# Maxima rows directly under the stacked rows, contractions over 72 and 75 rows, and ones by DMA

**Profiler page.** How to read it: one execution, slowest core, us unless ns; L and a number is a source line. 1 busy time by engine, 2 the same in 40 slices (tenths; PEclk the granted TensorE clock), 3 DMA queues, 4 the chain that set the end, 5 groups by cost and what they waited for, 6 DMA issues and landing times.

```text
span 495.0 us, 7854 instructions
## 1 busy us (share of the span) xinstructions
PE 387.6 (78%) x2912; PEld 204.3 (41%) x2928; DVE 303.8 (61%) x677; ACT 269.8 (55%) x379; POOL 204.3 (41%) x216
## 2 busy tenths in 40 slices
PE   4268794784797867998788797989789869888787
PEld 2134352442333424444434352545444435645355
DVE  4254949859977895797466761887334657281431
ACT  6863532364244324765664465555777769656642
POOL 5145657447339742364333524341633554010110
PEclk9987978788759777999998897999999999999979
DMA  6457230012211120120122003300120213100001
GB/s 193 115 158 263 55 99 1 13 36 67 64 60 44 33 93 4 34 65 1 49 84 65 1 4 98 97 5 12 37 66 17 68 50 100 38 1 26 1 0 42
DMA packets 36737, 27.96 MB, mean 56 GB/s; under 512 B 12495, under 2 KB 35727, under 8 KB 36444
## 3 DMA queue, kind: packets, MB, share of 16 engines
q1 hardware_dynamic: 36700, 27.47, 18.5%
HBM read 5.53 MB, written 1.05 MB: 13 GB/s over the span
## 4 chain that ended last, share of the span: by engine, by line
PE 46%; DVE 20%; ACT 15%; DMA 7%; issue 5%; POOL 5%; SPq 2%; ACTq 0%; DVEq 0%; POOLq 0%
PE ps_o L881 11%; PE ps_v L822 8%; ACT e L601 6%; DVE negm L707 6%; DMA q_flat<-m_tr 5%; PE ps_e L848 4%; DVE hat L661 4%; PE ps_v L828 2%; PE ps_e L857 2%; PE ps_e L906 2%; PE ps_e L854 2%; SPq L425 2%; PE ps_e L855 2%; DVE e L684 2%; ACT rot L566 2%
## 5 line engine op out<-in xcount | busy, mean ns | idle before, releaser
L601 ACT ACTIVATE e<-ps_e 77x1024 f32<-77x1024 f32 (+2 forms) x192 | 148.1, 807 | 116.9 <-PE ps_e L851 56.6
L707 DVE TENSOR_REDUCE negm<-ps_v 128x6 f32<-128x462 f32 (+5 forms) x272 | 156.4, 615 | 78.0 <-PE ps_v L828 42.7
L881 PE MATMUL ps_o<-e,v_st 77*32 77x512 f32 (+4 forms) x768 | 87.4, 528 | 9.4 <-POOL e L526 6.4
L822 PE MATMUL ps_v<-k_flat,q_flat 96*128 96x512 bf16 (+3 forms) x256 | 65.6, 327 | 12.9 <-DVE negm L707 11.3
L519 POOL TENSOR_TENSOR e<-e,weight_t 77x1024 f32<-77x1024 f32 x25 | 61.3, 2468 | 26.4 <-ACT e L601 26.2
L848 PE MATMUL ps_e<-q_flat,k_flat 128*128 128x384 bf16 (+3 forms) x240 | 55.2, 304 | 2.9 <-ACT e L601 2.2
L526 POOL TENSOR_SCALAR_AFFINE_SELECT e<-e 128x256 f32<-128x256 f32 x64 | 26.0, 408 | 69.1 <-ACT e L601 69.0
L364 POOL TENSOR_TENSOR rot<-rot,tab 128x512 f32<-128x512 f32 (+1 forms) x28 | 28.0, 1020 | 58.1 <-ACT rot L566 58.1
L497 POOL TENSOR_TENSOR rstd<-var,minus_half 128x4 f32<-128x4 f32 x16 | 16.3, 1018 | 73.8 <-DVE var L655 73.8
L828 PE MATMUL ps_v<-causal,ident 128*128 128x128 bf16 (+2 forms) x176 | 46.2, 262 | 0.0
L822 PEld LDWEIGHTS ps_v<-k_flat,q_flat 96*128 96x128 bf16 x256 | 23.9, 105 | 50.9 <-DVE negm L707 31.4
(11 more groups left out here) (110 smaller groups left out, 553.1 us busy)
## 6 DMA issues: line engine op xcount, KB each, us to landing
q_flat<-q SPq DMA_DIRECT2D x108, 128.0 KB
k_flat<-k SPq DMA_DIRECT2D x36, 128.0 KB
kc_flat<-kc SPq DMA_DIRECT2D x72, 19.2 KB
w<-in_weights SPq DMA_DIRECT2D x1, 1088.0 KB, 5.5
h_tr<-in_x_t SPq DMA_DIRECT2D x4, 256.0 KB, 2.8
resb<-in_x SPq DMA_DIRECT2D x4, 256.0 KB, 5.6
tab<-in_rope SPq DMA_DIRECT2D x1, 1024.0 KB, 8.4
out<-res SPq DMA_DIRECT2D x4, 256.0 KB, 2.3
```

The source lines that it names most:

```text
L601: act.activation(e[0:keys, place % 2, 2 * u:2 * u + 2, 0:cols], ps_e[0:keys, E_AT[at] % E_RING, :, 0:cols], ACT.Exp).then_inc(e_done, 1)
L707: dve.tensor_reduce(negm[n % RING][:, t, h:h + heads], src[:, 0:heads * keys].rearrange("p (h k) -> p h k", h=heads), AX_X, ALU.max, negat ...
L822: ins = pe.matmul(dst[:, m * keys:(m + 1) * keys], queries[0:M_ROW, h + m, t * P:(t + 1) * P], rhs, start=(m == 0 and a != LAYER0), stop=( ...
L881: ins = pe.matmul(ps_o[32 * j:32 * j + 32, S - cols:S], v_st[n % RING][0:keys, at_v:at_v + 32], e[0:keys, place % 2, j, 0:cols], start=fir ...
```

**Timings so far.**

| what | before |
|---|---|
| median of 3 runs | 495.57 us (495.24 to 498.53) |
| the profiled execution's own time | 496.77 us |
| its span in the trace | 495.0 us |
| mean granted TensorE clock | 0.91 |
| TensorE busy (matmul) | 387.6 us, 78% |
| VectorE, ScalarE, GpSimd busy | 303.8, 269.8, 204.3 us |
| chain that ended last | PE 46%, DVE 20%, ACT 15%, DMA 7% |

**Task.**

```python
# layer 0
scores = einsum('bhqd,bhkd->bhqk', qh, kh) / scale
scores = where(mask == 0, -1e9, scores)
m = max(scores, axis=-1, keepdims=True)
e = exp(scores - m) * mask
x = layernorm((e / (sum(e) + 1e-9)) @ vh @ Wo.T + bo + q)
# layer 1: rotary embedding on q and k
x = x + softmax(causal(q @ k.T)) @ v @ sa_wo + sa_bo
x = x + softmax(q @ kc.T) @ vc @ ca_wo + ca_bo
x = x + gelu(layernorm(x) @ fc1_w + fc1_b) @ fc2_w + fc2_b
```

**Patch.** The maxima go to rows 72 to 74, directly under the stacked rows, and the three rows of ones beside them are brought by DMA from a small tile that VectorE sets. The first pass contracts over 72 rows (96 before), the second over 75 (128 before). All eight fills go, and with them the waits of SyncE on them.

```diff
-M_ROW = 96
-REST_ROW = 64
+M_ROW = STACK
+K_ROWS = STACK + PARTS
...
-        fill = sb("fill", [P, 2])
+        ones16 = sb("ones16", [PARTS * H, S], BF16)
...
         @block.sync
-            sp.wait_ge(kc_set, Q_RING)
-            sp.wait_ge(qk_set, 1)
+            sp.wait_ge(ones_set, 1)
+            for stacked in kc_st:
+                sp.dma_start(stacked[M_ROW:K_ROWS], ones16[:, 0:SK]).then_inc(kc_ones_in, 16)
...
                 if kind == "q_parts":
-                    if n < Q_RING:
-                        sp.wait_ge(qk_set, n + 1)
-                    elif k == 0:
+                    if n >= Q_RING and k == 0:
...
                 if kind == "k_stack":
-                    if k_fills(n) == 1:
-                        sp.wait_ge(qk_set, Q_RING + RING)
-                    else:
+                    if k_fills(n) > 1:
...
                 if kind == "turn_max":
...
                         sp.dma_start(w[:, W_FIRST:N_W], weights[:, W_FIRST:N_W]).then_inc(rest_in, 16)
+                        for stacked in k_st:
+                            sp.dma_start(stacked[M_ROW:K_ROWS], ones16[:]).then_inc(k_ones_in, 16)
...
         @block.scalar
-            act.wait_ge(fill_set, 2)
-            to_fill = [(q, 0) for q in q_flat] + [(k, 1) for k in k_flat]
...
-            later_fills = {("kc_parts", 0): 1, ("q_parts", 1): 3}
-            fill_next()
...
-                        for _ in range(later_fills.get((kind, n), 0)):
-                            fill_next()
...
         @block.vector
-            dve.memset(fill[:, 0:1], 0.0).then_inc(fill_set, 1)
-            dve.memset(fill[:, 1:2], ONES_PAIR).then_inc(fill_set, 1)
-            for stacked in kc_flat:
-                dve.memset(rest_words(stacked), ONES_PAIR).then_inc(kc_set, 1)
+            dve.memset(ones16[:], 1.0).then_inc(ones_set, 1)
...
         @block.tensor
                 if kind == "score":
-                            rhs = k_st[n % RING][0:M_ROW, h + m, 0:keys]
+                            rhs = k_st[n % RING][0:STACK, h + m, 0:keys]
...
-                            rhs = kc_st[n % Q_RING][0:M_ROW, h + m, :]
-                        ins = pe.matmul(dst[:, m * keys:(m + 1) * keys], queries[0:M_ROW, h + m, t * P:(t + 1) * P],
+                            rhs = kc_st[n % Q_RING][0:STACK, h + m, :]
+                        ins = pe.matmul(dst[:, m * keys:(m + 1) * keys], queries[0:STACK, h + m, t * P:(t + 1) * P],
...
                 if kind == "exp":
+                        if n == 0:
+                            pe.wait_ge(kc_ones_in, 16 * Q_RING)
+                        if n == SELF * B:
+                            pe.wait_ge(k_ones_in, 16 * RING)
...
-                            ins = pe.matmul(dst, k_st[n % RING][:, h, kt * P:(kt + 1) * P], queries[:, h, kt * P:S],
+                            ins = pe.matmul(dst, k_st[n % RING][0:K_ROWS, h, kt * P:(kt + 1) * P], queries[0:K_ROWS, h, kt * P:S],
...
-                            pe.matmul(dst, kc_st[n % Q_RING][:, h, :], queries[:, h, :], start=True, stop=False)
+                            pe.matmul(dst, kc_st[n % Q_RING][0:K_ROWS, h, :], queries[0:K_ROWS, h, :], start=True, stop=False)
...
-                            ins = pe.matmul(pair[0:SK, jj, :], kc_st[n % Q_RING][:, h, :], queries[:, h, :],
+                            ins = pe.matmul(pair[0:SK, jj, :], kc_st[n % Q_RING][0:K_ROWS, h, :], queries[0:K_ROWS, h, :],
```

More of the change, by code:

```diff
@@ L55 @@
 NEVER = -3.0e38
-ONES_PAIR = float(np.array([0x3F803F80], np.uint32).view(np.float32)[0])
 SCALE = float(np.float32(1.0) / np.sqrt(np.float32(HD)))
@@ L313, in build @@
         started = sb("started", [P, 2])
-        fill = sb("fill", [P, 2])
+        ones16 = sb("ones16", [PARTS * H, S], BF16)
         first_in, tab_in, masks_in, rows_in, rest_in = (sem(f"{n}_in") for n in ("first", "tab", "masks", "rows", "rest"))
         inputs_in, x_in = sems(B, "inputs_in"), sems(B, "x_in")
-        fill_set, kc_set, m_set, qk_set, masks_set = (sem(f"{n}_set") for n in ("fill", "kc", "m", "qk", "masks"))
+        ones_set, m_set, masks_set = (sem(f"{n}_set") for n in ("ones", "m", "masks"))
+        kc_ones_in, k_ones_in = sem("kc_ones_in"), sem("k_ones_in")
         pool_set, idents_set, v_set = (sem(f"{n}_set") for n in ("pool", "idents", "v"))
@@ L395, in build @@
         block = stack.enter_context(nc.Block())
-        def rest_words(stacked):
-            return stacked[REST_ROW:P].bitcast(F32)
         @block.sync
@@ L631, in linked @@
                 dve.wait_ge(dve_done, links[0])
-            dve.memset(fill[:, 0:1], 0.0).then_inc(fill_set, 1)
-            dve.memset(fill[:, 1:2], ONES_PAIR).then_inc(fill_set, 1)
-            for stacked in kc_flat:
-                dve.memset(rest_words(stacked), ONES_PAIR).then_inc(kc_set, 1)
+            dve.memset(ones16[:], 1.0).then_inc(ones_set, 1)
             dve.memset(started[:], 0.0).then_inc(m_set, 1)
-            dve.memset(bias16_t[REST_ROW:P], 0.0).then_inc(m_set, 1)
+            dve.memset(bias16_t[P // 2:P], 0.0).then_inc(m_set, 1)
             for ring in m_all:
```

**After the run.** Slower: a run takes 6.1% more time than it did.

| | before | after |
|---|---|---|
| median time | 496.1 us (495.2 to 498.5, 4 runs) | 527.2 us (526.1 to 537.8, 4 runs) |
| ratio | | 1.061, 95% interval 1.056 to 1.066 |
| span of the profiled execution | 495.0 us | 525.8 us |
| mean granted TensorE clock | 0.91 | 0.83 |
| TensorE busy (matmul) | 387.6 us | 429.0 us |

The kernel became 6.1% slower. A kernel's medians are of all its runs and stand with their range; a ratio leaves disturbed runs out, and where none is given there were too few others.

A forecast was written before the change was run, and what follows sets the result against it. The prediction took SyncE's queue of stacking transfers to bound the start, where most of the change acts. It summed 495.57 us less 0.65 us to 494.9 us, with a range of 491.5 to 497.8 us.

The forecast's parts named there:

- The queue bounds the start: At the start, SyncE's queue needs item 1's key split at 29.28 and starts the key transfers at 29.93; gain 0.65 us.
- The added transfers are cheap: At the start, three transfers of ones should fit a queue gap; two more delay item 2's queries by some 0.6 us.
- Fewer rows don't shorten a matmul or a weight load: On TensorE, weight loads of 96 and 128 rows take 105 and 99 ns, so fewer rows should save nothing.
- Everything behind the start keeps its order: After the start, little of the 0.65 us gain can grow and some may be lost in slack; sum 494.9 us.
- The strongest slower case: On TensorE, fewer busy rows are granted less clock, 0.88 from 0.91: about 8 us more, 503 us; chance 0.07 for slower.

**Why the prediction was wrong.**

The main cause of the 31 us is the granted TensorE clock, which fell from a mean of 0.91 to 0.83 above all because the second pass contracts over 75 rows instead of 128. With the start and the fills of before and only the rows and the place of the maxima changed, the kernel took 531.8 us, as much as the whole change (527.2); with 128 rows put back in the second pass it took 501.3 us; with 128 rows put back only in the last cross-attention's second pass, 512.0 us (502.6 to 519.4). The first pass kept its 72 rows in all three. The rows taken away multiplied zeros by ones and gave no part of the result, yet they held the clock.

Point by point:

- *The queue bounds the start, so of 18 us of fills 0.65 us can be gained.* The reading was right: without fills the queue was as busy as before and the keys of item 1 went out without a gap. The 0.65 us did not come, because ScalarE's 1.28 us table load, hidden ahead of the first fill before, now followed TensorE's first result. The first maxima left at 36.80 us instead of 36.46 (35.82 to 36.46 in all seven kernels traced with the old start).
- *The added transfers are cheap; they push the queries of item 2 back by some 0.6 us, which nothing waits for next.* Against the 31 us they are cheap: three stood in a gap (2.35 us ahead of the first stacking transfer), two more took 1.49 us after the first maxima. But the queries of item 2 began at 41.12 us instead of 39.46, 1.66 us later, and the maxima of item 2 left at 103.33 us, where the seven kernels with the old start had them between 99.89 and 101.95. Whether the transfers brought this about was not tested.
- *Fewer rows don't shorten a matmul or a weight load; the count of columns sets the length.* The first half held at equal clock: the shortest second-pass matmul took 377 ns with 128 rows and with 75. In the Trainium skill, "TensorE: Matmul & The Clock Gate", section "LDWEIGHTS (loading the stationary operand)", the time of a weight load goes by its columns, not by the contraction; the trace agrees as to the rows, with a median of 98 ns for 128 columns at 128 rows and at 75 in the self-attention. As to the columns it does not: in the kernel before, loads of 77 columns in the last cross-attention took 116 ns at the median.
- *Everything behind the start keeps its order, so the sum is the time before less 0.65 us.* This is the step that failed. It had no term for the clock and carried the mean of 0.91 over unchanged, though the change acted on the two passes of every item, more than half of TensorE's busy time (65.6 + 37.7 us of first passes and 55.2 + 27.6 + 18.7 us of second passes, of 387.6). TensorE was busy 429.0 us instead of 387.6 for the same columns (16 of its 2928 matmuls are missing from the trace before, so the growth is a little less). The matmuls slowed down with the clock: the second pass of the last cross-attention had a median of 628 ns instead of 379.
- *The strongest slower case: a clock of 0.88 and 503 us, at a chance of 0.07.* The mechanism was named and was the one that came; its size and its chance were off. The mean fell to 0.83, and not evenly: from 1.00 to 0.69 in the last cross-attention's stretch, between the maxima of items 8 and 11, which grew by 18.9 of the 30.8 us. A uniform fall spread over TensorE's share of the chain couldn't show that.

That stretch was hit hardest because its clock fell most, and little of the fall was hidden: TensorE was busy for 58.12 of 69.17 us before and for 81.84 of 88.08 after. Why the clock fell more there than in the self-attention (0.96 to 0.90), where TensorE had been busy for as large a share (131.67 of 153.28 us), isn't shown. In layer 0 the clock was 0.80 before and 0.78 after. Items 0 to 3 took 1.8 us more there, but with the few rows and the old start they took no more than before (104.36 us against 104.94), so these 1.8 us are not shown to come from the rows.

Three things are open. About 6 us (501.3 against 495.3, ratio 1.016, interval 1.008 to 1.024) go with the first pass over 72 rows and the maxima in row 72 together; they were not separated. The new start with full rows was not run, so what it gains or loses by itself, beyond the 0.34 us at the first maxima, is not known. And the rows are not all that sets the clock: with 128 rows in both passes it was still 0.78 in layer 0, and with 75 rows in the self-attention that stretch took 155.81 us at 0.96 in one execution and 165.88 us at 0.88 in another, of two kernels that differ only in the cross-attention behind it.

**What to carry to other kernels.**

An edit that leaves every column of TensorE's work in place can still change its time: when contraction rows are cut, even rows of zeros, look at the granted clock stage by stage, before and after, ahead of any other explanation. Here the stage that lost most was one at full clock in which TensorE was busy 84% of the time. And before work is taken off one engine, look at what else its successor waits for: here a queue was busy until 0.65 us before it could take what the fills held up, so removing 18 us of work gained nothing that could be measured.

**What the runs showed of the hardware.**

- The granted clock fell to 0.50 and stayed there while TensorE was busy 19.91 of 20 us, with 75-row matmuls; the same work with 128 rows was at 1.00 with TensorE busy 14.85 of 20 us.
- Between the maxima of items 8 and 11 (the last cross-attention) the mean clock was 0.95, 0.83 and 0.69 with 128, 96 and 75 rows in the second pass (72 in the first, one execution each), though the shortest matmul took 377 ns with 128 rows and with 75.
- The cost was far from even per row: 128 to 96 rows cost 8.6 us, 96 to 75 rows 21.9 us (509.9 - 501.3 and 531.8 - 509.9; 7.0 and 17.9 us between the shortest runs).
- The rows are not all that sets the clock, nor the clock all that sets the time: in the stretch from item 3 to item 4 the clock was 0.78 before, 0.89 with 96 and 99 rows in the passes and 0.88 with 128 and 128, and the stretch took 51.58, 48.42 and 52.60 us, with VectorE busy for 42.69, 41.67 and 46.92.
- ScalarE's first table load (1.28 us) came right before its first activation and behind that one's wait: at 0.80 us when the first activation was a fill, at 6.65 us when it waited for TensorE.
